# Token ranks summed in the matmul accumulator, and the late block table and weights reordered

**Trace summary.** How to read it: one execution, slowest core, us unless ns; L and a number is a source line. 1 busy time by engine, 2 the same in 40 slices (tenths; PEclk the granted TensorE clock), 3 DMA queues, 4 the chain that set the end, 5 groups by cost and what they waited for, 6 DMA issues and landing times.

```text
span 597.2 us, 18136 instructions
## 1 busy us (share of the span) xinstructions
PE 546.6 (92%) x7401; PEld 425.7 (71%) x7401; DVE 443.4 (74%) x1145; ACT 377.8 (63%) x633; POOL 311.8 (52%) x312
## 2 busy tenths in 40 slices
PE   2789899999999999999999999999999989987994
PEld 1556677777777777777777777777777768877993
DVE  4564399569956995699569956993699678886773
ACT  3565567656765676567656765676567367666881
POOL 6244444354645464546454645464446368367774
PEclk9979999999999999999999999999999999999998
DMA  8590000000000000000000000002200128623330
GB/s 221 117 301 2 0 4 2 2 1 12 20 11 1 11 20 11 2 11 20 10 2 12 20 10 2 13 19 61 110 11 20 37 72 242 199 72 111 90 95 16
DMA packets 25555, 29.73 MB, mean 50 GB/s; under 512 B 5744, under 2 KB 21109, under 8 KB 25473
## 3 DMA queue, kind: packets, MB, share of 16 engines
q1 hardware_dynamic: 22688, 22.26, 13.2%
q0 software_dynamic: 2784, 6.32, 3.1%
HBM read 16.86 MB, written 12.16 MB: 49 GB/s over the span
## 4 chain that ended last, share of the span: by engine, by line
PE 65%; ACT 10%; DVE 9%; issue 6%; POOL 6%; DMA 2%; SPq 0%; POOLq 0%; ACTq 0%; DVEq 0%
PE shared L1332 28%; PE score L1332 25%; PE shared L1380 9%; POOL out_x L605 3%; PE shared L1328 2%; DVE max L996 2%; DVE prob L992 2%; ACT oT L733 2%; DVE max L991 2%; DVE prob_even L997 1%; ACT prob L770 1%; ACT pT L727 1%; ACT v2block L798 1%; ACT hnT L718 1%; ACT yT L921 1%
## 5 line engine op out<-in xcount | busy, mean ns | idle before, releaser
L727 ACT COPY pT<-shared 128x512 f32<-128x512 f32 x128 | 69.2, 595 | 8.1 <-PE shared L1380 8.1
L516 POOL TENSOR_TENSOR rstd_rows<-var_rows,minus_half 128x8 f32<-128x8 f32 (+1 forms) x16 | 21.5, 1343 | 96.3 <-DVE var_rows L964 47.3
L571 POOL TENSOR_TENSOR ffT<-ffT,tanh_g 128x512 f32<-128x512 f32 x32 | 40.9, 1280 | 46.5 <-DVE tanh_g L1041 44.0
L1332 PE MATMUL score<-oT,wo_s 64*128 64x256 f32 x512 | 59.3, 382 | 2.1 <-ACT oT L733 2.1
L564 POOL TENSOR_TENSOR stage<-stage,inv 128x1024 f32<-128x1024 f32 x16 | 30.3, 1895 | 51.4 <-DVE inv L1004 51.4
L1332 PEld LDWEIGHTS score<-oT,wo_s 64*128 64x128 f32 x512 | 51.4, 187 | 6.7 <-issue 3.5
L733 ACT COPY oT<-shared 128x512 f32<-128x512 f32 x64 | 34.4, 589 | 32.8 <-PE shared L1332 32.8
L605 POOL DMA_INDIRECT out_x<-qT,token_i x39 | 38.9, 997 | 25.2 <-DVE qT L1165 13.5
L792 ACT COPY qT<-shared 128x512 f32<-128x512 f32 x64 | 37.5, 586 | 19.8 <-PE shared L1332 15.6
L564 POOL TENSOR_TENSOR prob_even<-prob_even,inv 128x1024 f32<-128x1024 f32 x16 | 30.4, 1897 | 31.3 <-DVE inv L1004 30.3
L996 DVE TENSOR_REDUCE max<-score 128x16 f32<-128x1024 f32 x32 | 38.5, 1203 | 10.6 <-PE score L1332 10.6
(11 more groups left out here) (215 smaller groups left out, 1451.7 us busy)
## 6 DMA issues: line engine op xcount, KB each, us to landing
sorted_in<-filling SPq DMA_DIRECT2D x8, 642.5 KB, 4.8
qT<-sorted_in SPq DMA_DIRECT2D x39, 128.5 KB
expert_all<-in_experts SPq DMA_DIRECT2D x2, 2312.0 KB, 9.4
wo_s<-in_wo SPq DMA_DIRECT2D x2, 512.0 KB, 9.0
out_x<-qT,token_i POOLq DMA_INDIRECT x39, 2.4
x_s<-in_x SPq DMA_DIRECT2D x2, 256.0 KB, 4.2
expert_all<-in_ctx SPq DMA_DIRECT2D x2, 256.0 KB, 4.6
stage<-in_wq SPq DMA_DIRECT2D x1, 512.0 KB, 4.0
```

Of the source, the lines that this page charges most:

```text
L571: nc.gpsimd.tensor_tensor(ffT[:, p, :], ffT[:, p, :], tanh_g[:], ALU.mult).then_inc(gated_ready, 1)
L727: free(s, name, nc.scalar.copy(to[:, half * HP // 2:(half + 1) * HP // 2, :], take(s, name)[:].rearrange("p (h t) -> p h t", h=HP // 2)))
L1332: return nc.tensor.matmul(to, lhsT, rhs, start=start, stop=stop)
```

**Starting point.**

- median of 3 runs: 598.02 us (597.89 to 598.8)
- the profiled execution, own time: 598.94 us
- the profiled execution, span: 597.2 us
- TensorE, VectorE, ScalarE, GpSimd busy: 546.6, 443.4, 377.8, 311.8 us
- mean granted clock: 0.991 of full speed

**Reference program.**

```python
x = x + _L0_xattn_ref(_layernorm(x), ctx_1024, ...)
x = x + _L0_ffn_ref(_layernorm(x), ...)

# the end of _L0_ffn_ref
hn2 = _layernorm(x, ln2_g, ln2_b).reshape(-1, h)
logits = hn2 @ gate_w + gate_b
idx = jnp.argmax(logits, axis=-1)
mid = jax.nn.relu(jnp.einsum('th,ehf->etf', hn2, w1) + b1[:, None, :])
y = jnp.einsum('etf,efh->eth', mid, w2) + b2[:, None, :]
moe = y[idx, jnp.arange(hn2.shape[0])]
return x + moe.reshape(b, s, h)
```

**Patch.** In the two last steps `ranks` issues eight matmuls in place of two: the counts of tile 1, 2 and 3 tiles back are accumulated on top of the triangle's product, and four more of 8 columns sum the counts of the whole group. VectorE reads both in the accumulator, adds one base for all tiles, and moves the base on once at the end; ScalarE's copy goes. In `last_route` the second table is made in one piece ahead of block 14, ScalarE copies the weights of blocks 17 and 18 around its half of block 16 and not after it, and GpSimd adds the bias rows of blocks 11 to 13 ahead of the store of block 10.

```diff
--- before.py
+++ after.py
@@ -634,12 +634,13 @@
                 wait_read(pool, s, "P")
                 pool.wait_ge(scattered, 16 * TILES * (s.g - 1))
                 nc.gpsimd.tensor_tensor(rows_out[:, :, RT:RT + P], x1[:], z[:], ALU.add).then_inc(rest_sum, 1)
-                for b in range(10, 12):
-                    one_block(b)
+                one_block(10)
+                rest(11)
                 rest(12)
+                rest(13)
+                store(10)
 
             def last_route(s):
-                rest(13)
                 pool.wait_ge(positions_ready, groups)
                 pool.wait_ge(rest_sum, groups)
                 pool.wait_ge(filled, 16 * (1 + EXPERTS))
@@ -836,7 +837,6 @@
                 expert_weights(1)
                 turned_in(0)
                 one_block(0)
-                route_in(s)
                 one_block(1)
                 free(s, "H", affine(hnT, take(s, "H"), LN1_G, LN1_B))
                 act.wait_ge(attn2_consts, 2)
@@ -860,10 +860,13 @@
             def last_route(s):
                 turned_in(13)
                 half_mid(12)
-                route_in(s)
                 expert_weights(14)
-                for b in range(13, early):
+                for b in range(13, early - 1):
                     one_block(b)
+                act.wait_ge(experts_known, 2)
+                expert_weights(early)
+                half_mid(early - 1)
+                expert_weights(early + 1)
 
             def body(s):
                 if not s.attn1:
@@ -926,9 +929,6 @@
             for s in plan:
                 body(s)
 
-            act.wait_ge(experts_known, 2)
-            expert_weights(early)
-            expert_weights(early + 1)
             turned_in(early)
             for b in range(early, blocks):
                 one_block(b)
@@ -1057,16 +1057,25 @@
 
             def positions(s):
 
-                dve.wait_ge(ranks_read, s.g - 1)
                 dve.wait_ge(chosen_ready, s.g - 1)
-                for t in range(TILES):
-                    step(nc.vector.tensor_tensor(next_at[:, t + 1], next_at[:, t], rank_count[:, 1, t], ALU.add))
-                step(nc.vector.tensor_tensor(spots[:], next_at[:, 0:TILES], rank_count[:, 0], ALU.add))
+                if s.attn1:
+                    dve.wait_ge(ranks_read, s.g - 1)
+                    for t in range(TILES):
+                        step(nc.vector.tensor_tensor(next_at[:, t + 1], next_at[:, t], rank_count[:, 1, t], ALU.add))
+                    step(nc.vector.tensor_tensor(spots[:], next_at[:, 0:TILES], rank_count[:, 0], ALU.add))
+                else:
+                    dve.wait_ge(ranks_full, s.g - 1)
+                    ranks, counts = ranks_bank(s)[:, 0:TILES * EXPERTS], ranks_bank(s)[:, WIDE:WIDE + EXPERTS]
+                    step(nc.vector.tensor_tensor(spots[:], ranks.rearrange("p (t e) -> p t e", t=TILES),
+                                                 next_at[:, 0:1].to_broadcast([P, TILES, EXPERTS]), ALU.add))
                 step(nc.vector.tensor_tensor(spots[:], spots[:], chosen, ALU.mult))
                 step(nc.vector.reduce_sum(position[:], spots[:], AX_X))
                 nc.vector.tensor_copy(position_i[:], position[:]).then_inc(positions_ready, 1)
-                if s.attn2:
+                if s.attn1:
                     step(nc.vector.tensor_copy(next_at[:, 0], next_at[:, TILES]))
+                else:
+                    nc.vector.tensor_tensor(next_at[:, 0], counts, next_at[:, 0], ALU.add).then_inc(ranks_read, 1)
+                    dve.wait_ge(ranks_read, s.g - 1)
 
             def queries2_in(s):
                 dve.wait_ge(attn2_consts, 2)
@@ -1135,7 +1144,7 @@
             def last_ends():
 
                 half = (BLOCK - 1) / 2
-                step(nc.vector.scalar_tensor_tensor(out=rows_of[:], in0=next_at[:, TILES], scalar=half, in1=room_at[:],
+                step(nc.vector.scalar_tensor_tensor(out=rows_of[:], in0=next_at[:, 0], scalar=half, in1=room_at[:],
                                                     op0=ALU.add, op1=ALU.subtract))
                 step(nc.vector.tensor_scalar(rows_of[:], rows_of[:], TO_BLOCKS, None, ALU.add))
                 step(nc.vector.scalar_tensor_tensor(out=padded[:], in0=rows_of[:], scalar=TO_BLOCKS,
@@ -1229,9 +1238,8 @@
                 output(11)
                 one_block(13)
                 last_ends()
-                one_block(14)
                 rows_up_to(padded_end[:], padded[:], range(early, blocks), taken)
-                for b in range(15, early):
+                for b in range(14, early):
                     one_block(b)
                 output(early - 1)
 
@@ -1446,8 +1454,19 @@
             def ranks(s):
 
                 pe.wait_ge(chosen_ready, s.g - 1)
-                mm(ranks_bank(s)[:, 0:WIDE], below[:], chosen_wide[:])
-                mm(ranks_bank(s)[:, WIDE:2 * WIDE], ones[:, 0:P], chosen_wide[:]).then_inc(ranks_full, 1)
+                bank = ranks_bank(s)
+                if s.attn1:
+                    mm(bank[:, 0:WIDE], below[:], chosen_wide[:])
+                    mm(bank[:, WIDE:2 * WIDE], ones[:, 0:P], chosen_wide[:]).then_inc(ranks_full, 1)
+                    return
+                mm(bank[:, 0:WIDE], below[:], chosen_wide[:], stop=False)
+                for t in range(1, TILES):
+                    mm(bank[:, t * EXPERTS:TILES * EXPERTS], ones[:, 0:P], chosen_wide[:, 0:(TILES - t) * EXPERTS],
+                       start=False, stop=(t == TILES - 1))
+                for t in range(TILES):
+                    last = mm(bank[:, WIDE:WIDE + EXPERTS], ones[:, 0:P],
+                              chosen_wide[:, t * EXPERTS:(t + 1) * EXPERTS], start=(t == 0), stop=(t == TILES - 1))
+                last.then_inc(ranks_full, 1)
 
             def choices(s, to):
```

**Effect.** Change in run time: +0.5%.

| | before | after |
|---|---|---|
| median | 598.13 us (597.88 to 598.88, 10 runs) | 600.57 us (599.76 to 603.42, 10 runs) |
| ratio, 95% interval | | 1.005, [1.004, 1.0061] |
| profiled execution, own time | 598.94 us | 600.16 us |
| its span, mean granted clock | 597.2 us, 0.991 | 598.4 us, 0.994 |

Six of the ten executions after lie between 599.8 and 600.6 us at a mean granted clock of 0.993 to 0.994, four between 602.3 and 603.4 us at 0.986 to 0.988; the profile is of one of the six.

What follows compares the result with a forecast made beforehand. The end was taken to hang on one chain: TensorE's ranks, VectorE's positions, GpSimd's scatters, their landing, the late loads, 22 steady blocks. Tail -1.25 us plus drain +0.83 gave about -0.4 us: 597.6 us, range 596.4 to 598.6.

Steps and rivals of the forecast that it cites:

- The prediction's own way to the other side: Short matmuls cost 0.105 us a pass: drain loses 1.25 us, positions gain only 0.85, about 598.4 us; 0.13 for over 0.2% slower.
- The second table and the late weights are only kept out of the way: Last step: making them earlier gains nothing itself, since the late loads wait for the scatter's landing; no size given.
- the scatter's landing: End chain: GpSimd's four scatters land (3.00 us), then the first late blocks load (2.88 us), then 22 blocks run steadily.
- 0.075 us a pass for the short matmuls: TensorE's ranks: seven short matmuls cost 14 x 0.075 = 1.05 us in place of about 0.22, so 0.83 us more.
- the drain's loss is not won back by the attention behind it: Drain: 0.83 us on TensorE's path ahead of the turn of hn shifts the attention behind it by all of it.
- The positions stand 1.25 us earlier in the tail: Tail: ranks at about 531.75, then four small VectorE operations (0.89 us); positions at about 532.65 against 533.91, 1.25 us gained.

**Why the prediction was wrong.**

The forecast was 597.6 us, a small gain; the kernel became slower by 0.5% (600.57 us against 598.13), outside the range of 596.4 to 598.6 us. The main cause is the reordering that the prediction priced at nothing: with GpSimd's order and the table put back and everything else kept, the ratio to the kernel before fell from 1.005 to 1.0009. The second cause is the drain's short matmuls: with them put back too, it fell to 0.9991.

The profiles of these kernels, in none of which the clock falls in the last step, divide the loss in a like way: counted from the start of the drain, the program ends 1.4 us later than before with the whole change, 0.7 us later with GpSimd's order put back, 0.3 us later with the table put back too, and 0.3 us earlier with the drain's ranks put back as well. The shares depend on the order in which the parts are put back. The reordering beside the old ranks gave a ratio of only 1.0015 [1.0, 1.003], so most of its price is there only together with the new ranks. The prediction's own way to the other side, short matmuls at their full price and blocks that wait for the table, is in kind what came; it left out GpSimd and the clock.

**"The second table and the late weights are only kept out of the way": wrong.** It looked at when the table is ready and not at what VectorE leaves undone while it makes it. The table in one piece stands ahead of VectorE's work on block 14, so TensorE waits 2.03 us for it ahead of block 15 (before, 1.44 us ahead of block 16), and blocks 15 and 16 end so late that block 17 is turned behind them at once. With the drain's ranks and GpSimd's order put back, the first scatter came 0.79 us earlier than before, and the first late store 0.09 us later. The prediction held the scatter's landing for the last release of the late blocks, so that all that the positions gain would reach the end. That was so before the change, but with little to spare: the turns of the first two late blocks waited 0.23 and 0.95 us for their loads. In the changed kernel it is so no longer.

**GpSimd's bias rows: not looked at, and the larger part of the reordering's price.** Ahead of the store of block 10 they run while VectorE chooses the experts, and one comparison of 32 columns took 1.16 us and not 0.19. The ranks start 0.8 us later for it, on the chain. With GpSimd's order alone put back the comparison took 0.19 us again and the ratio was 1.003. Before the change the same additions fell on the four adds that the change takes out: the 1.71 us of those adds was largely this collision (free of it they took 0.77 us when only the reordering was run), so the prediction counted as a saving a wait that moved.
The Trainium skill says in "SBUF — State Buffer", section "Who interferes with whom", that a VectorE instruction with two SBUF inputs contends with a GpSimd instruction that reads SBUF. The trace agrees: the held-up comparison has two such inputs, and the first operation of the positions, which reads the accumulator, kept its 0.19 us beside GpSimd's additions at 532.89 us of the run with GpSimd's order put back, while the next one, with two SBUF inputs, took 0.39.
Not every meeting costs: in the profile before, an operation of the choice with two SBUF inputs started together with one of GpSimd's additions (both at 529.27) and took 0.19 us.

**"0.075 us a pass for the short matmuls": mis-sized.** No row gave this figure. They took 0.106 us, the bound that the prediction itself had named for the other side. So the drain lost 1.26 us and not 0.83 between the ranks and the turn of hn, and the short matmuls in the tail took 1.26 us longer as well. That the drain's loss is not won back by the attention behind it was right: added by itself to the kernel before, it gave 600.21 us against 598.41, a ratio of 1.0028 [1.0018, 1.0038], and the end of its profile was 1.2 us later against the drain's start.
The Trainium skill gives in "TensorE: Matmul & The Clock Gate", section "LDWEIGHTS (loading the stationary operand)", the time of a weight load as its columns over 1.2, in ns, so 107 ns for 128 columns. The trace agrees, with 106 ns a pass at 8 to 24 moving columns.

**"The positions stand 1.25 us earlier in the tail": right in kind, smaller in the end.** From the ranks' first matmul to the first of the four operations that form the positions the changed kernel takes 2.06 us and the kernel before 2.77: 0.7 us gained. With only this and the late weights left the kernel took 598.15 us against 598.64, a ratio of 0.9991 [0.9982, 1.0]: a small gain at most, since the late blocks then wait for blocks 15 and 16.

**TensorE's clock: not foreseen, and its part not settled.** In three of the experiments' profiles the granted clock fell from 1.00 to 0.50 for about 3.4 us in the last step: with the drain's ranks put back (twice), with all ranks put back, and with the table put back. Each fall came behind a wait of over 2 us for the table, or behind a wait for the held-up choice followed by the short matmuls; with both reorderings put back no execution was above 599.5 us. But the same waits also passed without a fall: 0.65 and 2.03 us in the changed kernel's profile, and 2.33 us with the drain's ranks and GpSimd's order put back. What decides between them is not shown.
The four executions of the changed kernel at 602.3 to 603.4 us have the lower mean clock (0.986 to 0.988), but no trace of one of them was taken, so that their excess is such a fall is inferred. The mean does not say where the clock was low: it was at 0.50 for about 6.8 us of the opening in the profile before and for about 3.4 us in that of the changed kernel, and executions of the kernel before at 0.987 also lay 0.7 to 1.2 us above the median timed with them. Why the run with the drain's ranks put back had the low mean clock (0.983 to 0.988) in all six executions stays open, and so does what the late weights do by themselves, which was not tried; from block 16's first matmul to its product the changed kernel takes 2.41 us and the kernel before 2.48, so no hold-up by them shows there.

**What to carry to other kernels.**

Before work is called out of the way because its result is early enough, ask what its engine holds back meanwhile: VectorE made a table early and kept TensorE from the next block. A matmul of a few columns with a full stationary operand cost its whole weight load here (0.106 us a pass), so several of them in place of small vector operations pay only where TensorE has slack. When an operation in a chain is slower than its twins, look for the neighbour engine's work beside it: taking the operation out does not take the collision out.

**What the runs showed of the hardware.**

A pass of TensorE with 128 stationary columns took 0.106 us at 8 to 24 moving columns, close to the 0.11 us at 128. A VectorE operation of 32 columns with two SBUF inputs took 1.16 us beside three back-to-back additions of 128x128 on GpSimd, and 0.19 us away from them; beside a single addition such operations took 0.19 to 0.52 us. With the table alone put back, TensorE's granted clock fell from 1.00 to 0.50 within a stretch in which the engine had been busy but for a wait of 0.65 us and 14 short passes, and was back about 3.4 us later; block 13's eight passes took 1.91 us in it, and 1.06 us in the changed kernel's profile, where the same wait and the same short passes left the clock at 1.00.
